# Rates of angle and decay worked out ahead of the mixer, one product of own C added by transfers, two transfers per stack, and a new order

**Profile.** How to read it: one execution, slowest core, us unless ns; L and a number is a source line. 1 busy time by engine, 2 the same in 40 slices (tenths; PEclk the granted TensorE clock), 3 DMA queues, 4 the chain that set the end, 5 groups by cost and what they waited for, 6 DMA issues and landing times.

```text
span 1088.8 us, 25306 instructions
## 1 busy us (share of the span) xinstructions
PE 983.9 (90%) x8702; PEld 802.3 (74%) x8702; DVE 923.8 (85%) x1487; ACT 853.7 (78%) x1771; POOL 347.1 (32%) x347
## 2 busy tenths in 40 slices
PE   4972598876899999999999999999999999999995
PEld 2532375654678888888888888888888888888874
DVE  5849622229999999999999999999999999999971
ACT  3954211118798999999999999999999999999972
POOL 1210665600043253322333323323323232433332
PEclk9995699987899999999999999999999999999998
DMA  7969575542454656665665656565666565666662
GB/s 245 317 222 397 156 199 167 177 104 71 137 159 143 191 153 178 180 187 163 178 179 166 186 168 197 148 196 156 189 172 191 164 171 170 174 180 174 172 184 57
DMA packets 150084, 193.75 MB, mean 178 GB/s; under 512 B 20958, under 2 KB 110223, under 8 KB 148544
## 3 DMA queue, kind: packets, MB, share of 16 engines
q1 hardware_dynamic: 114752, 146.70, 40.1%
q0 software_dynamic: 24672, 34.36, 16.8%
q10 hardware_dynamic: 10528, 11.01, 3.0%
HBM read 75.99 MB, written 40.63 MB: 107 GB/s over the span
## 4 chain that ended last, share of the span: by engine, by line
PE 63%; ACT 6%; issue 4%; DVE 2%; POOL 2%; DMA 0%; SPq 0%; ACTq 0%; POOLq 0%; DVEq 0%
PE ps L900 20%; PE ps L1036 9%; PE ps L980 6%; PE ps L1016 5%; PE ps L1027 5%; PE ps L1044 4%; PE ps L992 3%; PE ps L1005 3%; PE ps L968 3%; PE ps L956 3%; PE ps L926 2%; DVE conv L1380 1%; POOL plus_tile L1590 1%; ACT ps L1166 1%; POOL rms L1612 1%
## 5 line engine op out<-in xcount | busy, mean ns | idle before, releaser
L900 PE MATMUL ps<-early,win 128*128 128x256 f32 x1152 | 275.6, 390 | 11.1 <-DVE theta L1387 6.8
L900 PEld LDWEIGHTS ps<-early,win 128*128 128x128 f32 x1152 | 214.1, 193 | 46.2 <-DVE theta L1387 7.2
L1380 DVE SCALAR_TENSOR_TENSOR conv<-x_pre,col,conv 128x512 f32<-128x512 f32 x240 | 162.9, 745 | 6.3 <-ACT conv L1131 6.2
L1590 POOL DMA_INDIRECT plus_tile<-expert_d,slot_of x64 | 94.9, 1483 | 214.9 <-DMA out<-plus_tile 144.1
L1036 PE MATMUL ps<-wout,g 128*128 128x256 f32 x512 | 122.9, 383 | 2.5 <-ACT o_tile L1253 2.2
L1612 POOL TENSOR_TENSOR rms<-ms,cst 128x1 f32<-128x1 f32 x64 | 52.2, 816 | 212.3 <-ACT ms L1244 212.1
L1036 PEld LDWEIGHTS ps<-wout,g 128*128 128x128 f32 x512 | 93.4, 190 | 18.9 <-issue 7.8
L551 POOL DMA_INDIRECT r_tiles<-xn_d,token_of x72 | 68.9, 956 | 86.3 <-POOLq L408 48.5
L1596 POOL DMA_DIRECT2D plus_tile<-x x64 | 61.0, 958 | 101.1 <-ACT plus_tile L1237 101.0
L682 DVE TENSOR_TENSOR r_tiles<-ps,r_expw 128x256 f32<-128x256 f32 x72 | 25.5, 417 | 79.3 <-remote 49.7
L603 ACT ACTIVATE r_tiles<-ps 128x1024 f32<-128x1024 f32 x18 | 18.4, 1024 | 90.7 <-remote 59.1
(11 more groups left out here) (172 smaller groups left out, 2240.8 us busy)
## 6 DMA issues: line engine op xcount, KB each, us to landing
cin_s<-cin SPq DMA_DIRECT2D x128, 129.0 KB, 2.4
rep<-bc_d SPq DMA_DIRECT2D x128, 128.0 KB, 2.9
grow_s<-grow SPq DMA_DIRECT2D x128, 128.0 KB
bup_s<-bup SPq DMA_DIRECT2D x128, 128.0 KB, 2.1
cown_s<-cown SPq DMA_DIRECT2D x128, 128.0 KB, 2.4
expert_d<-r_tiles ACTq DMA_DIRECT2D x18, 512.0 KB
xn_d<-r_tokens SPq DMA_DIRECT2D x16, 512.0 KB, 4.3
xnT_d<-r_turned SPq DMA_DIRECT2D x4, 2048.0 KB, 24.1
```

Source lines behind the costliest of these rows:

```text
L900: last = nc.tensor.matmul(dst, win[:, kt, n * P:(n + 1) * P], xn_in[b][:, kt, :], start=(kt == 0), stop=(kt == KT - 1))
L1380: nc.vector.scalar_tensor_tensor(conv[:, ct, :], x_pre[:, ct, tap:tap + PT], c("conv_w", ct * D_CONV + tap), conv[:, ct, :], ALU.mult, ALU ...
L1590: pool.indirect_dma_start(plus_tile[m % 2][ch][:, :], None, expert_d, bass.IndirectOffsetOnAxis(ap=slot_of[:, t:t + 1], axis=0)).then_inc( ...
```

**Old kernel.**

| what | value |
|---|---|
| median of 3 runs | 1091.12 us (1090.02 to 1094.32) |
| profiled execution: its time / its span | 1090.6 us / 1088.8 us |
| busy share of the span: PE, DVE, ACT, POOL | 90%, 85%, 78%, 32% |
| chain that ended last: PE, ACT, issue, DVE | 63%, 6%, 4%, 2% |
| clip of theta, DVE, 128x512, from PSUM (line 1387) | 686 ns each, one per macro |
| theta times dt, DVE (line 1395); lam times dt, DVE (line 1402) | 677 ns; 683 ns, one per macro |
| square of theta, ACT (line 1145); lam from it, ACT (line 1148) | 641 ns once; 593 ns twice per macro |
| products for own C, DVE, 128x1024 (lines 1456, 1457) | 1216 and 1219 ns |
| sums for own C, DVE, 128x512 (lines 1463, 1464) | 682 and 685 ns |
| conv step, DVE, 128x512 (line 1380) | 745 ns, 15 per two macros |

**Reference program.**

```python
lora = jnp.tanh(x @ theta_w1) @ theta_w2                       # 48 wide inside
theta = jnp.clip(theta_base + lora, -pi / 2, pi / 2)           # per head and state pair
lambda_eff = lambda_base + viscosity_eta * theta ** 2
log_z = complex(-lambda_eff * dt, theta * dt)
...
cumlog = jnp.cumsum(log_z)                                     # angle and decay along the tokens
A = exp(cumlog[t] - cumlog[s]);  y = einsum(C, A * B, x * dt)  # and a carried state
```

**Modification.**

1. Theta is no longer made in the mixer. In the router block TensorE multiplies the hidden rows, 512 tokens at a time, ScalarE moves each result with a one-sided clip into the place of the turned tokens in SBUF, once these are stored. The four stores of the turned tokens therefore stand ahead of the loads of the weights.
2. In the expert block, ScalarE completes the clip and makes lam, VectorE multiplies both by dt, and both go to HBM (rates_d, 16.8 MB). dt is read, repeated over the partitions, for this (8.4 MB). In the mixer one transfer of 512 KB per macro brings the two rates, and the running sums are taken in place; it replaces the one of 48 KB.
3. Own C takes one product of 128x1024 and two of 128x512 rather than two of 128x1024 and two sums of 128x512. The first is stacked as before; the second is added onto it by two accumulating DMAs that GpSimd issues (256 KB each), for which the product on TensorE waits.
4. A stack is laid by two transfers rather than four, with the same bytes.
5. All five lists have a new order, about one macro deeper. x_tile, e_tile and o_tile of the other mixer (not run here) lie elsewhere.

```diff
# router block: sync, scalar, tensor
+                    sp.dma_start(wl2s[:, :], w_lora2s).then_inc(rest_in, 16)
+                    for n in range(4):
+                        part = slice(n * (TOKENS // 4), (n + 1) * (TOKENS // 4))
+                        sp.dma_start(xnT_d[:, :, part], turned[:, :, part]).then_inc(x_stored[n], 16)
                     sp.dma_start(w8, w_exp).then_inc(r_ew, 16)
...
+                    def keep_theta(n):
+                        act.wait_ge(x_stored[n * 4 // PIECES], X_STORED + 16)
+                        for j in range(IN_PIECE):
+                            act.wait_ge(theta_done, GROUPS + IN_PIECE * n + j + 1)
+                            nc.scalar.activation(theta_place(n, j), theta_banks[j], ACT.Relu, scale=-1.0, bias=k("clip")).then_inc(theta_kept, 1)
...
+                    def theta(n):
+                        pe.wait_ge(hidden_in[n % 2], HIDDEN_IN + 16 * (n // 2 + 1))
+                        for j in range(IN_PIECE):
+                            if n:
+                                pe.wait_ge(theta_kept, GROUPS + IN_PIECE * (n - 1) + j + 1)
+                            at = j // GROUPS2 * GT
+                            nc.tensor.matmul(theta_banks[j], wl2s[:, j % GROUPS2 * P:(j % GROUPS2 + 1) * P], early_hidden[n % 2][:, at:at + GT],
+                                             start=True, stop=True).then_inc(theta_done, 1)
+                    theta(0)
+                    theta(1)
                     for n in range(PARTS):
...
                             last = nc.tensor.matmul(bank(6)[:, 0:2 * SLOT_TILES], row_hot[:, t, :], id_hot[:, t, :, :], start=(t == 0), stop=(t == TILES - 1))
-                    last.then_inc(order_ready, 1)
+                        if n == PARTS - 1:
+                            last.then_inc(order_ready, 1)
+                        for p in ((2, 3), (4, 5), (6,), (7,))[n]:
+                            theta(p)
# expert block: sync, scalar, vector
+                    def store_rates(g):
+                        sp.wait_ge(rates_ready, GROUPS + 2 * (g + 1))
+                        for kind, src in enumerate((rate_theta(g), rate_lam[g % 2])):
+                            for half in range(2):
+                                sp.dma_start(rates_d[2 * g + half, :, kind, :, :], src[:, :, half * MT:(half + 1) * MT]).then_inc(rate_stored[g % 2], 16)
+                    for g in range(GROUPS):
+                        if g >= 2:
+                            sp.wait_ge(rates_ready, GROUPS + 2 * (g - 1))
+                        load_dt(rate_dt[g % 2], g * GT, GT, rate_dt_in[g % 2])
+                        if g:
+                            store_rates(g - 1)
...
+                    def rates(g):
+                        b = g % 2
+                        nc.scalar.activation(rate_theta(g), rate_theta(g), ACT.Relu, scale=-1.0, bias=k("span")).then_inc(theta_clipped, 1)
+                        act.wait_ge(theta_clipped, GROUPS + g + 1)
+                        after(act, rate_stored[b], RATE_PUT + 64 * (g // 2))
+                        nc.scalar.activation(rate_lam[b], rate_theta(g), ACT.Square, scale=-TWO_PI, bias=k("halfpi")).then_inc(theta_squared, 1)
+                        act.wait_ge(theta_squared, GROUPS + g + 1)
+                        for n in range(GROUPS2):
+                            last = nc.scalar.activation(rate_lam[b][:, n, :], rate_lam[b][:, n, :], ACT.Identity, bias=c("lbs", n), scale=c("etas", n))
+                        last.then_inc(lam_ready, 1)
...
                             evacuate(i + 1, b)
                             store(i, b)
+                            rates(2 * i + b)
...
+                        dve.wait_ge(rate_dt_in[b], RATE_PUT + 64 * (g // 2 + 1))
+                        dve.wait_ge(theta_squared, GROUPS + g + 1)
+                        nc.vector.scalar_tensor_tensor(rate_theta(g), rate_theta(g), CLIP, rate_dt[b], ALU.subtract, ALU.mult).then_inc(rates_ready, 1)
+                        dve.wait_ge(lam_ready, GROUPS + g + 1)
+                        nc.vector.tensor_tensor(rate_lam[b], rate_lam[b], rate_dt[b], ALU.mult).then_inc(rates_ready, 1)
# mixer
                 def stack(dst, src, cols, landed):
                     for half in range(2):
-                        for part in range(2):
-                            sp.dma_start(dst[part::2, half * GROUPS2:(half + 1) * GROUPS2, 0:cols], src[half::2, part, :, 0:cols]).then_inc(landed, 16)
+                        sp.dma_start(dst[:, half * GROUPS2:(half + 1) * GROUPS2, 0:cols], src[half::2, :, :, 0:cols]).then_inc(landed, 16)
...
-                    for landed in (grow_landed, cown_landed):
+                    for landed in (grow_landed, cown_summed):
                         pe.wait_ge(landed[b], STACK * (m // 2 + 1))
...
-                    nc.vector.tensor_tensor(prod[0][:, :, :, :], b_re, cin[:, :, :, 0:MT], ALU.mult).then_inc(s["bprod"], 1)
-                    nc.vector.tensor_tensor(prod[1][:, :, :, :], b_im, cin[:, :, :, 0:MT], ALU.mult).then_inc(s["bprod"], 1)
...
-                    nc.vector.tensor_tensor(cown[:, 0, :, :], prod[0][:, 0, :, :], prod[1][:, 1, :, :], ALU.subtract).then_inc(s["cown"], 1)
-                    nc.vector.tensor_tensor(cown[:, 1, :, :], prod[0][:, 1, :, :], prod[1][:, 0, :, :], ALU.add).then_inc(s["cown"], 1)
+                    nc.vector.tensor_tensor(cown[0][:, :, :, :], b_re, cin[:, :, :, 0:MT], ALU.mult).then_inc(s["cown"], 1)
+                    after(dve, cown_summed[(m + 1) % 2], STACK * ((m + 1) // 2))
+                    b_im1 = b_im[:, 0, :, :]
+                    nc.vector.scalar_tensor_tensor(cown[1][:, 0, :, :], cin[:, 1, :, 0:MT], -1.0, b_im1, ALU.mult, ALU.mult).then_inc(s["cown"], 1)
+                    nc.vector.tensor_tensor(cown[1][:, 1, :, :], b_im1, cin[:, 0, :, 0:MT], ALU.mult).then_inc(s["cown"], 1)
...
+                def front_add_own(m):
+                    b = m % 2
+                    pool.wait_ge(s["cown"], 3 * (m + 1))
+                    pool.wait_ge(cown_landed[b], STACK * (m // 2 + 1))
+                    for half in range(2):
+                        pool.dma_start(cown_s[b][:, half * GROUPS2:(half + 1) * GROUPS2, :], cown[1][half::2, :, :, :], accum_op=ALU.add).then_inc(cown_summed[b], 16)
```

More of the change, by code:

```diff
@@ L39 @@
 LEVELS = int(math.log2(CH))
+CLIP = 0.25
 TRIG = TWO_PI * (1.0 - 2.0 ** -22)
@@ L494, in _ @@
                         last.then_inc(id_ready, 1)
+                        for p in ((2, 3), (4, 5), (6,), (7,))[n]:
+                            keep_theta(p)
+                            if p + 2 < PIECES:
+                                load_hidden(p + 2)
+                @block.gpsimd
+                def _(pool):
+                    for b in range(2):
+                        nc.gpsimd.memset(early_hidden[b][32:LORA + 1, :], 1.0).then_inc(hidden_ones, 1)
                 @block.tensor
@@ L525, in _ @@
                 def _(sp):
-                    sp.wait_ge(x_stored, 64)
+                    for n in range(4):
+                        sp.wait_ge(x_stored[n], X_STORED + 16)
                     sp.wait_ge(da, 4)
@@ L531, in _, with load_dt @@
                     sp.wait_ge(dt_stored, 64)
+                    by_row = dtT_d.rearrange("(g x e) t -> x e g t", x=2, e=2)
+                    def load_dt(dst, first, count, landed):
+                        for e in range(2):
+                            for half in range(2):
+                                sp.dma_start(dst[e * HEADDIM + half:(e + 1) * HEADDIM:2, :, :],
+                                             by_row[half, e, :, first:first + count][None, :, :].broadcast_to([NBLK, GROUPS2, count])).then_inc(landed, 16)
+                    def store_rates(g):
[9 more added lines that the diff above has]
+                            store_rates(g - 1)
                     sp.wait_ge(dv, ROUTE_READ)
@@ L534, in _ @@
                         sp.dma_start(early_xn[m], xnT_d[:, :, m * MT:(m + 1) * MT]).then_inc(dt_stored, 16)
-                    by_row = dtT_d.rearrange("(g x e) t -> x e g t", x=2, e=2)
                     for m in range(2):
[L537 to L541, removed]
+                        load_dt(early_dt[m], m * MT, MT, dt_stored)
+                    sp.wait_ge(rate_stored[0], RATE_PUT + 64)
+                    for m in range(2):
+                        sp.dma_start(early_rates[m], rates_d[m, :, :, :, :]).then_inc(dt_stored, 16)
+                    store_rates(GROUPS - 1)
                     sp.wait_ge(dt_stored, 64 + 16 * (XN_BUFS + 2 * 5))
+                    for b in range(2):
+                        sp.wait_ge(rate_stored[b], RATE_PUT + 64 * (GROUPS // 2))
                 @block.gpsimd
@@ L708, in wb @@
                 return room.enter_context(nc.sbuf_tensor(name, shape, F32))
-            theta, angle, lam, frac = (wb(n, [P, GROUPS2, MT]) for n in ("theta", "angle", "lam", "frac"))
-            phase, decay = angle, lam
+            frac = wb("frac", [P, GROUPS2, MT])
```

(144 more changed lines are left out.)

519 lines of the change are left out of this document (218 added, 301 removed).

**Forecast.** The prediction took TensorE to bound the mixer and summed 1091 - 35 (theta's product) - 6 (mixer's start) + 10 (router) + 12 (experts) + 2 (late operands) = 1074 us, range 1050 to 1100.

**After the run.** Run time went up by 3.4%.

The changed kernel is slower: 1130.86 us (median of 9 runs, 1123.47 to 1133.61) against 1092.18 us (10 runs, 1089.55 to 1094.72) beside it. The ratio is 1.0345, 95% interval 1.0322 to 1.0368. The profiled execution took 1128.29 us, its span is 1126.5 us.

A forecast was written before the change was run, and what follows sets the result against it.

The forecast's parts named there:

- Theta's product costs the router 10 us more, with a clock that rises as the engine gets work: Router block: theta's product, 35 us in the mixer, would be 70 at half clock; with a rising clock, estimated 10 us more.
- TensorE is idle in the router 27 of 40 us, and five of the product's eight pieces stand ahead of the router's last product: Router block: TensorE's idle time, at half clock, was to take theta's product, with five of eight pieces before the last product.
- The expert part costs 12 us more, as larger packets and uneven load leave slack: Expert part: 25.2 MB more DMA, not all of which fits; estimated 12 us more.
- 75 us of all engines: Expert part: DMA time of the added 25.2 MB, at queue q10's rate of 337 GB/s for all sixteen engines.
- a share of 0.6 in some 110 us: Expert part: its length of some 110 us, with a DMA share of 0.60 already taken at 150 to 200 us.
- The mixer is bound by TensorE; without theta's product it runs 35 us shorter: Mixer: TensorE, busy 698.5 of 700 us, stays the bound; losing 1.09 us per macro over 32 saves 35 us.
- VectorE's 3.3 us: Mixer: VectorE loses 3.3 us per macro and ScalarE 1.8, so TensorE should stay the bound at about 23.9 us per macro.
- Six us less at the mixer's start: Mixer's start: clip, angle and lam leave a chain where VectorE and ScalarE are full, some 6 us less.
- Late operands cost 2 us in the mixer, the DMA share rises from 0.62 to 0.79: Mixer: accumulating transfers and loaded rates raise the DMA share from 0.62 to about 0.79; 2 us given for late operands.
- The way to the other side was named, with its two parts: Router and experts: theta at half clock, 30 us more, and experts stretched by 25 give 1105 us; slower by over 0.5%: 0.18.

**Why the prediction was wrong.**

The prediction was 1074 us, with a range of 1050 to 1100; measured were 1130.86. The main cause of the slower time is that what left the mixer came back in two places that could not take it: the router, where theta's product runs at half clock in line with the router's own work (+53.5 us), and the expert part, whose DMA engines the rates' transfers overfill (+35.2 us). Against them stand 51 us from the mixer. With seven eighths of theta's products cut to 64 of 512 tokens and the transfers of the rates cut to 2 of 16 groups, the kernel took 1064.39 us, 66 us less than the changed kernel and 2.4% less than the kernel before.

- **Theta's product costs the router 10 us more, with a clock that rises as the engine gets work.** This is the step that failed most. Measured: +53.5 us, a granted clock of 0.50 (1.2 GHz) from 80 us to the first gather. TensorE was busy 13.0 of 13 us from 84 to 97 us and the clock did not rise. It is the product's 49 rows that hold it there: with the same products over 128 rows, the added weights zero, the clock was 0.75 to 0.90 in the same windows, the router ended 20.1 us sooner and the kernel took 1106.5 us. The Trainium skill, page "TensorE: Matmul & The Clock Gate", section "What's actually happening", says that activity releases the throttle. The products over 128 rows agree with it; those over 49 rows kept TensorE fully busy at half clock, and there the measurement decides.
- **TensorE is idle in the router 27 of 40 us, and five of the product's eight pieces stand ahead of the router's last product.** Idle time in a chain of dependent steps is not room, and the pieces were miscounted. The router's steps go from VectorE to ScalarE to TensorE, four times; by the order of the lists seven pieces stand ahead of the fourth sorting product, and the eighth ahead of the end of the block, behind which the gathers start. Theta's evacuations stand ahead of ScalarE's next part, so each round waits for the pieces before it: the sorting products came 3.9 us apart before and 13.0 to 19.8 after, and VectorE, which had been the busiest engine there (25.5 of 27.7 us), waited 47.5 us for the last one. TensorE's wait for ScalarE did not grow (15.2 us in all, 19.2 before); what grew is theta's own 56.4 us. With the products cut short, which still took 20.6 us, the router was 33.3 us shorter than in the changed kernel and still 20.2 longer than before, and the timeline shows ScalarE's evacuations in the line.
- **The expert part costs 12 us more, as larger packets and uneven load leave slack.** Mis-sized: 35.2 us. The prediction counted 75 us of all engines on top of a share of 0.6 in some 110 us, which is 141 us of work (0.6 x 110 + 75) and so 31 us too much for it; the discount to 12 had no row behind it. The 75 was right and the 110 was not: by share and length the part held 74 us of all engines before (0.57 of 130.1 us) and 145 after (0.88 of 165.3), 71 more. Only 56 were free, so 15 us could not fit however the transfers lay; the rest of the 35.2 comes with a share of 0.54 in the part's first 35 us and 0.71 in its last 30, against 1.05 and 347 GB/s from 200 to 300 us. With 22 of the 25.2 MB left out, the part took 132.8 us instead of 165.3 (130.1 before) and the kernel 1099.32 us; with the transfers kept and the work of ScalarE and VectorE on the rates nearly gone, 159.1 us and 1123.49. The Trainium skill, page "DMA: Bandwidth & Descriptors", section "Where 436 GB/s comes from", gives about 358 GB/s as the limit of one core between HBM and SBUF. The 355 and 366 GB/s of 200 to 280 us lie near it, but the router's loads and stores moved 407 GB/s from 80 to 100 us, so it was no limit there, and the measurement decides.
- **The mixer is bound by TensorE; without theta's product it runs 35 us shorter.** Right in direction, wrong in what bounds it. With that product over 8 of 256 tokens, which took about half of its time off TensorE, the kernel before did not get faster (1089.73 against 1091.06 us): VectorE then had 0.2 us of idle time in 600. With two of VectorE's products for own C cut to 32 of 256 tokens, 1.9 us per macro less, the kernel gained 7.4 us, and with both cuts 20.0 us. Two engines stood within about a per cent of each other; TensorE's 99.8% busy did not rule VectorE out at 98.7%. The change takes work off both (theta's product; 3.3 us of VectorE per macro), and ScalarE too. That the mixer's full run got 49.1 us shorter, and not 35 or nothing, fits this but is not shown by it: what in these 49 us is the product, what VectorE's relief and what the new order was not taken apart in the changed kernel. The prediction counted VectorE's 3.3 us only as a reason why TensorE stays the bound; on the kernel before, less work on VectorE is also a condition of the gain.
- **Six us less at the mixer's start.** Measured: 1.9 us, from 44.6 to 42.7.
- **Late operands cost 2 us in the mixer, the DMA share rises from 0.62 to 0.79.** The share rose to 0.83, and with two accumulating transfers per macro TensorE was still busy 682.64 of the 700 us from 350 on. The longest wait of TensorE for a transfer in this stretch was 3.4 us, once, for bup, and none of 0.8 us or more in total was for the summed own C.
- **The way to the other side was named, with its two parts,** half clock and stretched experts, at 1105 us. Its sum has 30 us for the router and 25 for the experts; 53.5 and 35.2 were measured.

**What to carry to other kernels.**

Work that moves from a bound stage to an earlier one costs what that stage charges for it: look at the clock, the chain and the DMA share there before its idle time is counted as room, count in the written order of the lists what stands ahead of each step, and do not discount a sum of transfers that says that they do not fit. When two engines are busy to within about a per cent of each other, relieving one can give little or nothing, as here (1.3 and 7.4 us alone, 20.0 together); cut both in a test before a bound is named. A stage whose DMA engines are full next to one where they are idle (here 0.05 from 120 to 150 us, 1.05 from 200 to 250) is a reason to send the transfers earlier, which was not tried here.

**What was not expected of the hardware.**

- TensorE fully busy for 13 us with products of 49 rows stayed at the half clock (with the rates' transfers cut, the clock was 0.97 from 82 to 85 us under the same products and 0.50 again from 85 us on, so it is not without exception); the same products over 128 rows got 0.75 with 9.45 us busy in the same window. The median record went from 1057 to 592 ns, and the kernel from 1130.86 to 1106.5 us.
- In the mixer, accumulating transfers of 16.8 MB raised the queue q0 from 34.36 to 51.14 MB and its share of the engines' time from 16.8% to 24.6% of the span. As an estimate that lays all the growth of the queue on them, the added 16.8 MB took 16 x (0.246 x 1126.5 - 0.168 x 1088.8) = 1507 us of single engines, 11 GB/s for each, about as much as the queue's other transfers got before (34.36 MB in 16.8%, 11.7 GB/s). No wait of TensorE of 0.8 us or more came of it.
